# First attention setup: unsplit fp32 key and value products, stacked rank products, loads in parts, rests on GpSimd

## The edit

- Keys and values are unsplit fp32 products: per group 2 x 4 of 154 columns, straight from the loaded weights. The contexts arrive zero-padded from the host, one for the text and one for the image tokens, and the low rank rows are written by ScalarE into the context tile. The split of weights and contexts is gone from ScalarE, GpSimd and VectorE.
- The two rank products of a group are one fp32r product each: the high and low parts are stacked along the contraction (3 x 32 rows, high/high, low/high, high/low).
- Loads of Wk, Wv, Wq and Wo come in 4 parts of 2 groups each, x in two parts (4 and 12 tiles).
- The rests of Wq and Wo go from VectorE to GpSimd.
- The deviations are made by a Newton iteration on VectorE, for the first 4 tiles within the setup; the statistics of the other 12 tiles stand among the items of B, and their deviations in front of the attention's loop.
- The dummy products ahead of the first group are 10 instead of 24; one dummy fp32 product of 256 columns (`busy`) stands in each group.

```diff
     def tensor(pe):
         def keys_values(gi):
-            pe.wait_ge(s_wl, 2 * (gi + 1))
+            pe.wait_ge(s_w[part_of(gi)], 32)
             wait(pe, s_bl, gi - 1)
             for i in range(2):
-                for k in range(NC):
-                    j = k + 1 if k else i
-                    last = product(nc, ps_kv[:, gi % 2, i, :], (wh[gi % 2][:, 0, i, k, :], wl[gi % 2][:, 0, i, k, :]),
-                                   (chw[:, j * JB:j * JB + JP], clw[:, j * JB:j * JB + JP]), k == 0, k == NC - 1)
+                o = ps_kv[:, gi % 2, i, 0:JB]
+                flat = lambda a: a.rearrange("p b j -> p (b j)")
+                nc.tensor.matmul(o, raw[i][:, 0, cols(gi)], flat(c[:, i]), start=True, stop=False)
+                nc.tensor.matmul(o, raw[i][0:CP, 1, cols(gi)], flat(c[0:CP, 2]), start=False, stop=False)
+                for k in range(CK):
+                    last = nc.tensor.matmul(o, raw[i][0:CP, CK + k, cols(gi)], flat(ci[:, k]), start=False, stop=k == CK - 1)
             last.then_inc(s_kv, 1)
+
+        def low_ranks(gi):
+            for r, (up, down) in enumerate(((qus, qds), (ods, ous))):
+                wait(pe, s_us, 2 * gi + r - 1)
+                pe.wait_ge(s_rl, 2 * (r + 1) if part_of(gi) == 0 else 5 + r)
+                nc.tensor.matmul(ps_u[:, r, 0:D], up[:, cols(gi)], down[:], start=True, stop=True).then_inc(s_u, 1)
+
+        def busy(times):
+            for _ in range(times):
+                nc.tensor.matmul(ps_b[:, 0, 0, :], raw[0][:, 0, 0:P], raw[0][:, 0, 0:D], start=True, stop=True)
...
-        pe.wait_ge(s_cl, 3)
-        warm(24)
+        warm(10)
+        pe.wait_ge(s_low, 2)
         keys_values(0)
-        pe.wait_ge(s_al, 2)
+        keys_values(1)
+        busy(2)
+        low_ranks(0)
+        busy(1)
         for gi in range(G):
-            for r, (up, down) in enumerate(((qu, qd), (od, ou))):
-                wait(pe, s_us, 2 * gi + r - 1)
-                nc.tensor.matmul(ps_u[:, r, 0:D], up[:, cols(gi)], down[:], start=True, stop=True).then_inc(s_u, 1)
             if gi + 1 < G:
-                keys_values(gi + 1)
+                if gi:
+                    keys_values(gi + 1)
+                low_ranks(gi + 1)
+                busy(1)
             else:
...
     def gpsimd(pool):
...
         for gi in range(G):
-            for i in range(2):
-                pool.wait_ge(s_wh, 2 * gi + i + 1)
-                wait(pool, s_kv, gi - 1)
-                gp.tensor_tensor(wl[gi % 2][:, 0, i], raw[i][:, :, cols(gi)], wh[gi % 2][:, 0, i], ALU.subtract).then_inc(s_wl, 1)
+            for r, (src, high, dst) in enumerate(((wq, qh[:, gi % 2], ql[:, gi % 2]), (wo, oh[:, gi], ol[:, gi]))):
+                pool.wait_ge(s_uh, 2 * gi + r + 1)
+                gp.tensor_tensor(dst, src[:, gi, :], high, ALU.subtract).then_inc(s_ul, 1)

     def vector(dve):
...
+        def sums(gi):
+            dve.wait_ge(s_q[part_of(gi)], 64 if part_of(gi) == 1 else 32)
+            for r, dst in enumerate((wq, wo)):
+                dve.wait_ge(s_u, 2 * gi + r + 1)
+                v.tensor_tensor(dst[:, gi, :], dst[:, gi, :], ps_u[:, r, 0:D], ALU.add).then_inc(s_us, 1)
...
         for gi in range(G):
-            for r, (src, high, dst) in enumerate(((wq, qh[:, gi % 2], ql[:, gi % 2]), (wo, oh[:, gi], ol[:, gi]))):
-                dve.wait_ge(s_uh, 2 * gi + r + 1)
-                v.tensor_tensor(dst, src[:, gi, :], high, ALU.subtract).then_inc(s_ul, 1)
-            if gi >= 2:
...
             if gi + 1 < G:
+                sums(gi + 1)
                 low_diagonal(gi + 1)
             else:
+                prepare.aggregate(dve, 0, tiles)
+                prepare.statistics(dve)
+                deviation.seed(dve, 0)
                 for i in range(EARLY):
+                    deviation.refine(dve, 0, 1 + i)
                     low_outputs(i)
+            if gi in (G - 3, G - 2):
+                for _ in range(2):
+                    prepare.tile_statistics(dve, tiles)
+                    tiles += 1
             for k in range(DK):
...
-        prepare.aggregate(dve, done, NT)
-        prepare.statistics(dve)
-        deviation.dve(dve)
         opening.vector(dve, EARLY - 1)
         for i in range(EARLY, len(b_items)):
             low_outputs(i)
             opening.vector(dve, i)
+            for _ in range(2):
+                if tiles < NT:
+                    prepare.tile_statistics(dve, tiles)
+                    tiles += 1
+        prepare.aggregate(dve, prepare.FIRST, NT)
+        prepare.statistics(dve)
+
+    def deviations(dve):
+        deviation.make(dve, 1)
```

More of the change, by code:

```diff
@@ L153, in __init__, with load @@
         self.nc, self.g, self.x = nc, g, x
-        self.s_x, self.s_c, self.s_st = sem("prep_x_loaded"), sem("prep_const"), sem("prep_stats")
+        self.s_x, self.s_c, self.s_st = [sem(f"prep_x_loaded{i}") for i in range(2)], sem("prep_const"), sem("prep_stats")
         self.s_zf, self.made = sem("prep_zero_tile"), 0
-    def load(self, sp):
-        sp.dma_start(self.g.X[:], self.x.rearrange("(t p) d -> p t d", p=P)).then_inc(self.s_x, 16)
+    FIRST = 4
+    def load(self, sp, i):
+        ts = slice(self.FIRST, NT) if i else slice(0, self.FIRST)
+        sp.dma_start(self.g.X[:, ts, :], self.x.rearrange("(t p) d -> p t d", p=P)[:, ts, :]).then_inc(self.s_x[i], 16)
     def zero_slots(self, sp):
@@ L197, in tile_statistics @@
     def tile_statistics(self, dve, t):
-        if t == 0:
-            dve.wait_ge(self.s_x, 16)
+        if t in (0, self.FIRST):
+            dve.wait_ge(self.s_x[t // self.FIRST], 16)
         self.nc.vector.bn_stats(self.g.stats[:, t, :], self.g.X[:, t, :]).then_inc(self.s_st, 1)
@@ L294, in link, with seed @@
         dve.wait_ge(self.s_r, self.done)
-    def make(self, dve, i):
+    def seed(self, dve, i):
         v, ts = self.nc.vector, self.groups[i]
@@ L301, in make, with refine @@
         self.link(dve, v.tensor_scalar(half, t, -0.5, None, ALU.mult))
-        for _ in range(3):
+    def refine(self, dve, i, times):
+        v, ts = self.nc.vector, self.groups[i]
+        half, y, t = self.g.ve[:, ts], self.g.rstd[:, ts], self.g.sq[:, ts]
+        for _ in range(times):
             self.link(dve, v.tensor_tensor(t, y, y, ALU.mult))
@@ L305, in make @@
             self.link(dve, v.scalar_tensor_tensor(out=y, in0=t, scalar=1.5, in1=y, op0=ALU.add, op1=ALU.mult))
+    def make(self, dve, i):
+        self.seed(dve, i)
+        self.refine(dve, i, 3)
 def first_setup(nc, ctx, own, g, L, w, sem, prepare, opening):
     T = f"as{L.n}_"
[L315 to L318, removed]
+    deviation = NewtonDeviation(nc, g, sem, T + "ln", (0, prepare.FIRST, NT))
+    G, n, hp, dh = L.groups, L.n_g, L.hp, L.dh
+    PARTS = 4
+    s_c, s_w = sem(T + "context_loaded"), [sem(f"{T}wk_wv_loaded{i}") for i in range(PARTS)]
+    s_q, s_lq, s_bo = [sem(f"{T}wq_wo_loaded{i}") for i in range(PARTS)], sem(T + "low_rank_loaded"), sem(T + "bo_loaded")
+    s_zero, s_zl, s_al = sem(T + "zeroed"), sem(T + "v_low_zeroed"), sem(T + "alpha")
     s_lk, s_low = sem(T + "ctx_lora"), sem(T + "ctx_lora_copied")
-    s_ch, s_cl = sem(T + "context_high"), sem(T + "context_low")
-    s_wh, s_wl = sem(T + "wk_wv_high"), sem(T + "wk_wv_low")
+    s_rh, s_rl = sem(T + "ranks_high"), sem(T + "ranks_low")
     s_kv, s_bh, s_bl = sem(T + "kv"), sem(T + "block_diagonal_high"), sem(T + "block_diagonal_low")
@@ L325, in first_setup @@
     s_b, s_bhi, s_blo = sem(T + "b"), sem(T + "b_high"), sem(T + "b_low")
-    G, n, hp, dh = L.groups, L.n_g, L.hp, L.dh
     HD = L.heads * dh
     NC = 2 * CK
-    JB, JP = NB * KEYS, 256
-    org = KEYS - IPA
+    JB = NB * KEYS
+    R3 = 3 * RANK
     with ExitStack() as staged:
         raw = [staged.enter_context(nc.sbuf_tensor(T + name, [P, NC, HD], FP)) for name in ("wk", "wv")]
-        rh, rl = (staged.enter_context(nc.sbuf_tensor(T + name, [P, 1, 2, NC, P], FR)) for name in ("wh0", "wl0"))
     g.Bh[L.n], g.Bl[L.n] = (own.enter_context(nc.sbuf_tensor(f"{name}{L.n}", [P, NB, L.chunks, D], FR)) for name in ("B_high", "B_low"))
@@ L336, in first_setup @@
     pb = lambda name, shape: ctx.enter_context(nc.psum_tensor(T + name, shape, FP))
[L337 to L341, removed]
+    c, ci = sb("ctx", [P, CK + 1, NB, KEYS]), sb("ctx_ipa", [CP, CK, NB, KEYS])
     wq, wo, bo = sb("wq", [P, G, D]), sb("wo", [P, G, D]), sb("bo", [1, D])
@@ L357, in first_setup @@
     b_items = [(b, c0, min(2, L.chunks - c0)) for b in range(NB) for c0 in range(0, L.chunks, 2)]
-    small = [(kd, w["kd"]), (vd, w["vd"]), (al, w["alphas"].to_broadcast([RANK, 4])), (c, w["ctx"]), (ci, w["ctx"])]
-    ranks = [(qu, w["qu"]), (qd, w["qd"]), (od, w["od"]), (ou, w["ou"])]
-    outer = [(wq, w["wq"]), (wo, w["wo"]), (bo, w["bo"])]
+    small = [(kd[:], w["kd"]), (vd[:], w["vd"]), (al[:], w["alphas"].to_broadcast([R3, 4])),
+             (c[0:CP, 0], w["ctx_text"][:, 0]), (c[0:CP, 1], w["ctx_text"][:, 0]), (c[0:CP, 2], w["ctx_text"][:, 1]),
```

(136 more changed lines are left out.)

19 lines of the change are left out of this document (9 added, 10 removed).

## What the kernel has to compute

```python
q_in = x @ Wq + _lora(x, q_down, q_up, q_alpha)        # _lora(t, d, u, a) = t @ d @ u * a / 32
org_ctx, ipa_ctx = context[:, :73, :], context[:, 73:, :]
k_in = org_ctx @ Wk + _lora(org_ctx, k_down, k_up, k_alpha)
v_in = org_ctx @ Wv + _lora(org_ctx, v_down, v_up, v_alpha)
out = _attention(q_in, k_in, v_in)                     # 16 heads of 64
out = out + _attention(q_in, ipa_ctx @ Wk_ipa, ipa_ctx @ Wv_ipa)
return out @ Wo + bo + _lora(out, o_down, o_up, o_alpha)
```

## The kernel as it stood

| | before |
|---|---|
| time, median of 3 runs | 873.58 us |
| profiled execution, its own time | 873.4 us |
| its span | 871.1 us |
| PE / PEld busy | 92% / 85% |
| DVE / ACT / POOL busy | 74% / 53% / 29% |
| mean granted clock of TensorE | 0.971 |
| VectorE busy, 30 to 60 us | 5.67 to 5.81 us of every 6 |
| granted clock, 14 to 66 us | 1.00 in each stretch |
| granted clock, 8 to 14 and 66 to 72 us | 0.72 |

### Profiler output for the unedited kernel

The page is one execution under the profiler, slowest core; times in us unless marked ns, Lnnn a source line. Parts: engine busy times, 40 slices in busy tenths (PEclk is TensorE's granted clock), DMA queues, the critical chain, the costliest instruction groups (busy, mean ns, idle before and its releaser), DMA issues. The chain is left out here.

```text
span 871.1 us, 17482 instructions
## 1 busy us (share of the span) xinstructions
PE 799.6 (92%) x5943; PEld 743.7 (85%) x5943; DVE 645.7 (74%) x1343; ACT 462.5 (53%) x999; POOL 252.7 (29%) x212
## 2 busy tenths in 40 slices
PE   8999999997889999999999999977899778989977
PEld 6878999996589999999999999855888646989877
DVE  4896999996785447888888875776887678766647
ACT  3653233332474466777777765643455453635644
POOL 8511322321005530142244433240122102523430
PEclk9999999999898999999999999998999979999999
DMA  8990000000404257577677658823000051534334
GB/s 299 306 224 1 1 0 2 0 1 1 157 1 134 98 166 288 209 221 217 229 240 241 226 143 290 303 32 96 1 1 1 1 206 48 160 110 116 104 98 157
DMA packets 55792, 111.70 MB, mean 128 GB/s; under 512 B 8306, under 2 KB 41684, under 8 KB 48948
## 3 DMA queue, kind: packets, MB, share of 16 engines
q1 hardware_dynamic: 44148, 93.29, 32.0%
q0 software_dynamic: 9408, 15.53, 7.5%
q10 hardware_dynamic: 2176, 2.10, 0.7%
HBM read 82.19 MB, written 28.70 MB: 127 GB/s over the span
## 5 line engine op out<-in xcount | busy, mean ns | idle before, releaser
L2174 POOL DMA_INDIRECT accumulated<-m_yo,m_token x39 | 79.3, 2034 | 187.5 <-ACT m_yo L2329 152.5
L143 PE MATMUL e_ps_o<-e_w2h,e_hh 128*128 128x256 f32 x440 | 122.8, 279 | 4.6 <-DVE e_hl L2375 4.6
L145 PE MATMUL e_ps_o<-e_w2h,e_hl 128*128 128x256 f32 x440 | 122.0, 277 | 0.0
L144 PE MATMUL e_ps_o<-e_w2l,e_hh 128*128 128x256 f32 x440 | 121.9, 277 | 0.0
L2309 ACT ACTIVATE e_hf<-e_ps_h,e_b1s 128x256 f32<-128x256 f32 (+1 forms) x248 | 97.8, 445 | 41.9 <-PE e_ps_h L145 28.7
L1064 POOL TENSOR_TENSOR at_pr<-at_pr,at_inv 128x1168 f32<-128x1168 f32 (+2 forms) x48 | 58.6, 1235 | 201.4 <-DVE at_inv L901 201.4
L143 PE MATMUL e_ps_h<-e_xh,e_w1h 128*128 128x256 f32 x384 | 110.9, 289 | 5.5 <-issue 5.5
L144 PE MATMUL e_ps_h<-e_xl,e_w1h 128*128 128x256 f32 x384 | 108.5, 283 | 0.0
L145 PE MATMUL e_ps_h<-e_xh,e_w1l 128*128 128x256 f32 x384 | 108.2, 282 | 0.0
L143 PEld LDWEIGHTS e_ps_o<-e_w2h,e_hh 128*128 128x128 f32 x440 | 82.8, 188 | 5.6 <-DVE e_hl L2375 5.6
L2375 DVE TENSOR_TENSOR e_hl<-e_hf,e_hh 128x512 fp32r<-128x512 f32 (+1 forms) x124 | 71.4, 624 | 18.9 <-ACT e_hh L2315 18.9
(11 more groups left out here) (431 smaller groups left out, 2305.3 us busy)
## 6 DMA issues: line engine op xcount, KB each, us to landing
e_w1s<-in_m_w SPq DMA_DIRECT2D x24, 1024.0 KB, 4.8
e_w2s<-in_m_w SPq DMA_DIRECT2D x24, 1024.0 KB, 7.2
slots_in<-zero SPq DMA_DIRECT2D x20, 258.0 KB, 9.0
e_xin<-slots_in SPq DMA_DIRECT2D x16, 258.0 KB, 4.8
last_slots_in<-zero SPq DMA_DIRECT2D x14, 258.0 KB, 8.6
d_xin<-last_slots_in SPq DMA_DIRECT2D x10, 258.0 KB, 2.8
d_results<-last_results SPq DMA_DIRECT2D x10, 256.0 KB, 4.9
as_wk<-in_a_wk SPq DMA_DIRECT2D x2, 1024.0 KB, 9.5
```

The lines of the kernel that those rows point to most:

```text
L143: nc.tensor.matmul(out, lh, rh, start=start, stop=False)
L144: nc.tensor.matmul(out, lh, rl, start=False, stop=False)
L145: return nc.tensor.matmul(out, ll, rh, start=False, stop=stop)
L2174: nc.gpsimd.indirect_dma_start(out=g.acc, out_offset=bass.IndirectOffsetOnAxis(ap=token[:, n, a:a + 1], axis=0), in_=yo[:, q, a, :], in_of ...
```

## Timing with the edit

Change in run time: -0.88%.

The changed kernel took 866.62 us (median of 17 runs, 857.77 to 869.6) against 874.37 us for the kernel before, timed alongside (17 runs, 867.98 to 879.5). The ratio is 0.9912, with a 95% interval from 0.9887 to 0.9937: 0.9% faster, 5 to 10 us. The profiled execution has a span of 864.0 us (871.1 before), TensorE busy 91%, VectorE 74%, ScalarE 52%, GpSimd 28%, mean granted clock 0.966.

What follows compares the result with a forecast made beforehand. TensorE was taken to set the pace of the setup's groups, VectorE close behind. Groups -5, start -6, wait about -2 and VectorE's opening work +4 sum to -9 us, with 864 us predicted, range 856 to 871 us.

Steps and rivals of the forecast that it cites:

- A step of 4.3 us: Setup groups, TensorE: fp32 keys and values, stacked rank products, a dummy and A take about 4.3 us a step, not 5.15.
- The groups give back 5 us: Setup groups: six full steps, shortened from 5.15 to about 4.3 us each, give back about 5 us.
- The start gives 6 us: Start of setup: weights' quarter lands near 9 us, first part of A at about 17 us instead of 23.14, 6 us sooner.
- The 1.85 us wait goes, the opening costs 4 us: TensorE's 1.85 us wait behind the deviations goes; Newton steps and twelve aggregations before the attention's loop cost VectorE about 4 us.
- The way to the other side: Setup groups: TensorE waits for ScalarE to GpSimd, falls to 1.2 GHz, six 8.6 us steps, about 890 us; slower chance 0.05.
- Nothing behind depends on the end of the setup: Kernel after the setup: nothing there depends on when the setup ends, so the whole -9 us should come through.

## Review

### Why the prediction was right, and where its terms were off

The forecast was 864 us, in a range from 856 to 871 us, from a sum of -9 us; measured were 866.62 us, 7.75 us (0.9%) under the kernel before. The likeliest of the three outcomes stated, faster by over 1% (0.53), did not come; the second, within 1% (0.42), did. The mechanism held, and the main cause is the one forecast: the setup of the first attention got shorter, since TensorE, which sets the pace of its eight groups, begins earlier and has less to do in each, and VectorE, which pressed close behind, was relieved at the same time. In the two profiles the setup is 5.83 us shorter, read at the third addition of the attention's output to x: 4.31 us at the start and 3.33 us in the groups, less 1.81 us given back behind them.

The groups' share was put to runs. With TensorE's work put back by dummy products alone, an undisturbed step from one group to the next took 4.91 us instead of 3.63 (5.15 before), and the ratio went from 0.9912 to 0.9959. With the statistics and the rests (the low parts of Wq and Wo) put back on VectorE instead, steps grew to 4.55 us and the ratio was 0.995. Neither relief alone held the short step; at the third addition 3.12 and 4.67 of the 5.83 us were left. The start's share is read from the two traces; no run put the old start back.

That the sum came so near is partly luck, since its terms were off in opposite directions:

- **A step of 4.3 us.** It was to come from 2.55 us of keys and values, 0.25 us of rank products, 0.53 us of a dummy product and 1.0 us of A. An undisturbed step took 3.63 us, by the starts of its parts 2.00, 0.34, 0.25 and 1.03 us. The keys and values made most of the difference: a product of 154 columns took 0.26 us, not the 0.32 us scaled from the rank products before (0.53 us for 256 columns), while a dummy product of 256 columns adds only 0.43 us to a step. The Trainium skill, page "FP8 and Floating Point Precision", section "TensorE Precision Notes", states that true fp32 takes four passes through the array. By that an estimate, at one column per clock, is four times 154 columns at 2.4 GHz, 0.257 us; the trace agrees with its 0.26 us.
- **The groups give back 5 us.** With the step as short as it was, seven steps should have given 10.6 us, yet the stretch from the first part of A (the product of the query weights and the keys) to the last shrank by 3.33 us (36.02 to 32.69). This term was mis-sized for a wait that the prediction did not see. The split of the later rank factors into high and low parts was queued on ScalarE and VectorE ahead of the sums of group 1 (Wq and Wo with their low rank parts added) and waited there for its load till 21.2 us. TensorE stood still for 2.51 us, and the group behind it, 6.24 us long, ran at a granted clock of 0.50, the lower of the two levels. With the rank factors loaded and split in four parts, this wait and the slow group vanish, the last part of A starts 5.7 us earlier, and the kernel took 859.7 us (4 runs). The Trainium skill, page "TensorE: Matmul & The Clock Gate", section "Architectural detail: the array is 16× 32×32, not 1× 128×128", states that the queues of ScalarE and VectorE are strictly first in, first out. The trace agrees: sums whose operands were there at 18 us ran at 24.05 us, behind a split that waited 4.18 us. With the split only moved behind these sums, the last part of A came 4.2 us earlier.
- **The start gives 6 us.** It gave 4.31 us (first part of A at 18.83 us, not 23.14, and not the 17 forecast). The first keys began 4.80 us sooner (10.55 us against 15.35): the first quarter of the weights landed 1.5 us before the half had (12.05 us), and the 3.3 us in which casts, rests and dummies stood between that load and the first product are gone. But the quarter landed at 10.5 us, not near 9, and the rank products of the first group waited 0.23 and 0.57 us for their splits.
- **The 1.85 us wait goes, the opening costs 4 us.** The net of these was forecast at +2 us and measured at +1.81 us, but both parts were too large, so this agreement is luck. The items of B (the product of the values and the output weights) still wait for VectorE, in three pieces of 0.52, 0.47 and 0.37 us. And the deferred statistics and Newton chain, 6.4 us of work on VectorE, cost only 1.2 to 1.9 us: that is what the third and first addition of the attention came earlier by when they were moved back into the groups. The clock's share was not forecast: before, the granted clock was 0.72 from 66 to 72 us, behind the wait of 1.85 us; now it is 0.88 and 0.83 from 72 to 84 us, behind a wait of 1.94 us in the opening.
- **The way to the other side.** It said that the shorter groups would wait for the longer chain from ScalarE to GpSimd, and that TensorE would fall to 1.2 GHz through six groups, for 890 us. The fall came in one group, for 2.7 us, and behind another wait, the one for the split; the rests on GpSimd held TensorE up by 0.63 us once. With dummy products in the wait, the clock stayed at 1.00, and the last part of A came 2.9 us earlier, though nothing useful was done sooner ahead of the group.
- **Nothing behind depends on the end of the setup.** This held: the offset of 5.83 us at the third addition is still 5.84 us at the fourteenth.

What stays open: behind the third addition the profiles of the changed kernel and its variants take 758.9 to 765.3 us with the same code, so the timed ratios can't tell the changed kernel (0.9912) from its variants one by one; their differences rest on one trace each. Of the 7.75 us measured, 5.83 us are found in the setup. In the profile of the changed kernel another 1.75 us come with the last two additions of the attention, which five of its six variants don't show.

### What to carry to other kernels

Where two engines are near their limit in a loop, read both: putting back either one's work undid most of what the step had gained here (4.91 and 4.55 us instead of 3.63, with 5.15 us before), so a change that relieves only one should be forecast to stop at the other. When loads are cut in parts, look at what stands behind each wait for a part in the queues of the slower engines: work for a later part belongs behind the ready work of the present one (4.2 us here for moving a few lines, the avoided fall of the clock included). And price a wait of TensorE with the slow group that may follow: 2.51 us of waiting cost another 2.7 us here.

### What the hardware showed that was not expected

Filling a wait with useless products made the kernel's groups end sooner: six dummy products of 2.6 us in all kept the granted clock at 1.00, and the following group took 3.51 us instead of 6.24. Where the split was only moved behind the sums, the same rank products waited 0.16 and 0.52 us, and the clock did not fall there either. The length of a wait alone doesn't tell whether the clock falls: ahead of the same item of B, a wait of 1.74 us was followed by a granted clock of 0.60 and 0.55 from 56 to 60 us with the statistics put back, and a wait of 2.03 us by 1.00 with the rests put back too; what decided it no run here shows. The rests of 128x256 elements took 0.73 us on GpSimd and 0.42 us on VectorE, yet moving them to GpSimd was right, since it had the time.
